# A state-space scan: decays in PSUM, one input product in four on GpSimd, rows of C by DMA, and adding up in 64x64 pieces

## The chip, the cores and the metric

The kernel runs on one core of one Trainium2 chip, as one launch. The metric is the device time of that launch in microseconds (us). The engines are TensorE (PE in the rows; its weight loads are PEld), VectorE (DVE), ScalarE (ACT), GpSimd (POOL) and SyncE (SP), which here only issues DMAs.

## The reference, cut to what matters

The reference is a four-layer network on images of 16 x 128 x 16 x 16. The change touches the mixer of layer 1, a selective state-space scan with D_INNER = 256 channels and D_STATE = 16 states, over 16 sequences of 256 positions:

```python
xc = silu(conv1d(xin) + conv_b)
xdbl = xc @ x_proj_w.T
dt, Bm, Cm = xdbl[..., :8], xdbl[..., 8:24], xdbl[..., 24:]
dt = softplus(dt @ dt_proj_w.T + dt_proj_b)
A = -exp(A_log)
def step(h, (dt_t, B_t, C_t, x_t)):
    dA = exp(dt_t[..., None] * A)
    h = dA * h + (dt_t * x_t)[..., None] * B_t[:, None, :]
    return h, einsum('bdn,bn->bd', h, C_t)
y = ys + xc * D
y = y * silu(z)
out = y @ out_proj_w.T
```

## The kernel before

The 4096 positions (16 sequences of 256) lie along the free dimension, the 256 channels as two halves h of 128 partitions. Three stages make the mixer; each is a block with one program per engine, ordered by semaphores alone, and a stage starts when the one before has ended.

**state_space_inputs (L538)** makes xc, gate, dt, dtx = dt * xc and the rows of B and C. TensorE projects, VectorE copies the result from PSUM to xd (L682): rows 0 to 7 are dt, 64 to 79 are B, 96 to 111 are C. VectorE then splits rows 64 to 127 of xd into three bfloat16 parts whose sum is the float32 value (L687 to L691: copy, subtract, copy, subtract, copy), and SP stacks the parts of B into m.bs and those of C into m.cs by six DMAs (L579 to L583), 48 rows each. Behind the split stand VectorE's two L697 (one per half); ScalarE's queue is the first half's L648, Exp of what the first L697 made (L653), the second half's L648, and so on, and the second L697 waits for the latter.

**state_space_scan (L707)** works through 8 chunks c of 512 positions and, in each, through the 16 states n: 128 steps t = 16 c + n, each on [128 partitions, 2 halves x 512]. A step is:

- TensorE, spread (L738): row n of B, and row n of C, is spread over all 128 partitions by a matmul of the selector m.pick with the stacked parts, into the PSUM banks b_bc and c_bc.
- ScalarE (L782): decay = exp(a * dt), one activation per half (L788), into SBUF; then a copy of c_bc to SBUF (L793), from where GpSimd reads it.
- VectorE (L805): input = dtx * b_bc into PSUM (L810), then the scan h = decay * h + input (L816), one instruction over both halves and both sequences of a chunk; the first element of each sequence has decay 0, cleared by GpSimd (L854).
- GpSimd (L844): hc = h * C in SBUF (L850).
- TensorE, add_up (L748): for each half a float32 matmul of the identity with hc, added up over n in two PSUM banks y_ps (L754). The last two of a chunk come in the next chunk's first two turns (L761).

TensorE's program is in order: spread n, add_up n - 2, spread n + 1, add_up n - 1, and so on. b_bc, c_bc, decay, h and hc have two buffers each, input has one. Behind n = 1 of the next chunk VectorE ends the chunk before: y + D * xc (L826, one instruction per half), a signal y_read, for which the first add_up of the chunk waits, and gate = gate * y (L830). SP has nothing in this stage but the clearing of old semaphores.

**state_space_output (L863)** is a matmul with the output weights, from the end of the scan on.

Of the kernel before, what the change touches and what calls it, by code (L numbers as in the profile page):

```python
# [23 lines left out]
P = 128  # L24
# [513 lines left out]
def state_space_inputs(nc, core, w, m):  # L538
# [3 lines left out]
    with stage(nc, core, "ssin", "in_w", "w_in", "cleared", "proj", "proj_out", "conved", "silu", "xproj", "xproj_out", "split",  # L542
               "stacked", "dt_mm", "dt_v", "dt_abs", "dt_exp", "dt_ln", "a_exp", "chain") as (s, buf):
# [22 lines left out]
        with nc.Block(no_gpsimd_drain=True) as block:  # L566
            @block.sync
            def _(sp):
                zero_last(core, sp)
                sp.dma_start(in_w[:, :], w["L1_in_wT"]).then_inc(s["in_w"], 16)  # L570
                sp.dma_start(dt_w[:, :], w["L1_dt_wT"]).then_inc(s["w_in"], 16)
                sp.dma_start(vecs[:, :, :], w["L1_vecs"]).then_inc(s["w_in"], 16)
                sp.dma_start(m.a[:, :, :], w["L1_A_log"]).then_inc(s["w_in"], 16)
                sp.dma_start(m.d[:, :], w["L1_D"]).then_inc(s["w_in"], 16)
                sp.dma_start(m.out_w[:, :, :], w["L1_out_wT"]).then_inc(s["w_in"], 16)
                sp.wait_ge(s["cleared"], 2)
                for at, lo, n in ((0, 0, DTR), (64, DTR, NS), (96, DTR + NS, NS)):
# [5 lines left out]
                sp.wait_ge(s["stacked"], 96)  # L583
# [84 lines left out]
            def _(dve):  # L668
# [18 lines left out]
                rest = xd[64:P, :]  # L687
                for q in range(3):
                    chain(dve.tensor_copy(parts[q][64:P, :], rest))
                    if q < 2:  # L690
                        chain(dve.tensor_tensor(rest, rest, parts[q][64:P, :], ALU.subtract))  # L691
                dve.sem_inc(s["split"], 3)
                for h in range(HALVES):
                    if h == 1:
                        dve.wait_ge(s["stacked"], 96)
# [11 lines left out]
def state_space_scan(nc, core, m):  # L707
# [3 lines left out]
    with stage(nc, core, "scan", "b_bc", "c_bc", "c_sb", "cleared", "decay", "input", "h", "hc", "summed", "y_read",  # L711
               "chain") as (s, buf):
# [4 lines left out]
        decay = [room_tm[:, u, :].rearrange("p (h b n) -> p h b n", h=HALVES, b=2) for u in range(2)]  # L717
        h_st = [room_cm[:, u, :].rearrange(half, h=HALVES) for u in range(2)]
        hc = [room_cm[:, 2 + u, :].rearrange(half, h=HALVES) for u in range(2)]
        c_sb = [buf(f"c{u}", [P, BANK]) for u in range(2)]  # L720
# [7 lines left out]
        b_bc, c_bc, y_ps = [bank(0), bank(1)], [bank(2), bank(3)], [bank(4), bank(5)]  # L728
        inp = core.ps[:, 6 * BANK:8 * BANK].rearrange(half, h=HALVES)

        with nc.Block(no_gpsimd_drain=True) as block:
# [3 lines left out]

            @block.tensor
            def _(pe):
                def spread(c, n):  # L738

                    t, u, later = c * NS + n, n % 2, (c is not first or n >= 2)  # L740
                    if later:
                        wait_turn(pe, s["input"], t - 1, core.passed)
                    pe.matmul(b_bc[u], m.pick[:, n, :], m.bs[:, chunk(c)], start=True, stop=True).then_inc(s["b_bc"], 1)  # L743
                    if later:
                        wait_turn(pe, s["c_sb"], t - 1, core.passed)
                    pe.matmul(c_bc[u], m.pick[:, n, :], m.cs[:, chunk(c)], start=True, stop=True).then_inc(s["c_bc"], 1)

                def add_up(c, n):  # L748

                    if n == 0 and c is not first:  # L750
                        pe.wait_ge(s["y_read"], c)
                    pe.wait_ge(s["hc"], c * NS + n + 1)
                    for h in range(HALVES):
                        last = pe.matmul(y_ps[h], core.ident[:, :], hc[n % 2][:, h, :], start=n == 0, stop=n == NS - 1)  # L754
                    last.then_inc(s["summed"], 1)

                def add_up_last(c, n):

                    pe.wait_ge(s["hc"], c * NS + n - 1)
                    for h in range(HALVES):  # L760
                        last = pe.matmul(y_ps[h], core.ident[:, :], hc[n][:, h, :], start=False, stop=n == 1)  # L761
                    last.then_inc(s["summed"], 1)


                first = 0
                for n in range(NS):
                    spread(first, n)
                    if n >= 2:
                        add_up(first, n - 2)
                with pe.Fori(1, NB) as c:  # L770
                    for n in range(NS):
                        spread(c, n)
                        if n >= 2:
                            add_up(c, n - 2)
                        else:
                            add_up_last(c, n)
                for n in range(2):
                    add_up_last(NB, n)

            @block.scalar  # L780
            def _(act):
                def step(c, n):  # L782
                    t, u, later = c * NS + n, n % 2, (c is not first or n >= 2)
                    if later:
# [5 lines left out]
                    if later:  # L790
                        act.wait_ge(s["hc"], t - 1)
                    act.wait_ge(s["c_bc"], t + 1)
                    act.activation(c_sb[u][:, :], c_bc[u], ACT.Copy).then_inc(s["c_sb"], 1)  # L793
# [10 lines left out]
            def _(dve):  # L804
                def step(c, n):  # L805
                    t, u, later = c * NS + n, n % 2, (c is not first or n >= 2)
                    dve.wait_ge(s["b_bc"], t + 1)
                    if c is not first or n:
                        dve.wait_ge(s["h"], t)
                    dve.tensor_tensor(inp, m.dtx[:, :, chunk(c)], over(b_bc[u], 1, HALVES), ALU.mult).then_inc(s["input"], 1)  # L810
                    dve.wait_ge(s["input"], t + 1)
                    dve.wait_ge(s["decay"], t + 1)
                    if later:
                        dve.wait_ge(s["hc"], t - 1)

                    dve.tensor_tensor_scan(h_st[u].rearrange("p h n -> p (h n)"),  # L816
                                           decay[u].rearrange("p h b n -> p (h b n)"),
                                           inp.rearrange("p h n -> p (h n)"), 0.0, ALU.mult, ALU.add)\
# [13 lines left out]
                first = 0  # L832
                for n in range(NS):
                    step(first, n)
                with dve.Fori(1, NB) as c:
                    for n in range(NS):
                        step(c, n)
                        if n == 1:
                            finish(c - 1, c * HALVES)
                finish(NB - 1, NB * HALVES)  # L840

            @block.gpsimd
            def _(pool):
                def step(c, n):  # L844
                    t, u, later = c * NS + n, n % 2, (c is not first or n >= 2)
                    if later:
                        pool.wait_ge(s["summed"], t - 1)
                    pool.wait_ge(s["c_sb"], t + 1)
                    pool.wait_ge(s["h"], t + 1)
                    pool.tensor_tensor(hc[u], h_st[u], over(c_sb[u][:, :], 1, HALVES), ALU.mult).then_inc(s["hc"], 1)  # L850

                first = 0
                for u in range(2):
                    pool.memset(decay[u][:, :, :, 0:1], 0.0).then_inc(s["cleared"], 1)  # L854
                for n in range(NS):
                    step(first, n)
                with pool.Fori(1, NB) as c:
                    for n in range(NS):
                        step(c, n)
# [27 lines left out]
def state_space(nc, core, w):  # L887

    with ExitStack() as ctx:
# [5 lines left out]
        m.bs, m.cs = buf("bs", [3 * NS, T], BF16), buf("cs", [3 * NS, T], BF16)  # L895
# [795 lines left out]
def metaformer(nc, w, out):  # L1691
    with ExitStack() as ctx:
# [15 lines left out]
        core.results = nc.dram_tensor("results", (LAYERS * 2 * T, C), F32).ap()  # L1708
        core.last_stage = (ExitStack(), {})
# [97 lines left out]
```

## Time and profile before

| | us |
|---|---|
| three runs: lowest, median, highest | 2250.95, 2252.32, 2252.86 |
| the profiled execution, its own time | 2252.44 |
| its span, first to last instruction | 2250.7 |
| of it the scan stage, 735.5 to 1237.6 | 502.1 |

The profile is one execution on the chip. A group of instructions is named by its line in the kernel, its engine and operation, and the tiles that it writes and reads (xn_tm, xn_cm and dt_room are old buffers that the scan uses again). Busy time says how long an engine was at work, "mean ns" how long one instruction took. In a timeline each row begins with the start in us from the span's start and the duration in us; behind "idle before" stands how long the engine had idled and who ended that. PEclk is the granted clock of TensorE as a share of 2.4 GHz.

### The profile page before, as it was taken

The numbers are of one execution on the slowest core, as the hardware profiler recorded it, in microseconds if no ns is written. First come the engines' busy times: TensorE is split into PE (matmuls) and PEld (weight loads), VectorE is DVE, ScalarE is ACT, GpSimd is POOL, SyncE is SP. The second block draws the span as 40 slices with busy tenths as digits, with TensorE's granted clock in tenths as the row PEclk, the third lists the DMA queues.
The fourth block names the chain that finished last, engine by engine and source line by source line (L and its number), as shares of the span: only waits on it lengthen the run. The fifth ranks groups of instructions, "written<-read, shape, count | busy, mean of one in ns | idle before, by whom it ended". The sixth has DMA issues, their size and how long they took to land. (4 is left out here: it accounts for less than half of the span.)

```text
span 2250.7 us, 30593 instructions
## 1 busy us (share of the span) xinstructions
PE 1500.4 (67%) x7272; PEld 1094.0 (49%) x7273; DVE 1366.6 (61%) x2894; ACT 863.9 (38%) x1737; POOL 874.7 (39%) x759
## 2 busy tenths in 40 slices
PE   4499950898075677766766331944329945899993
PEld 2388840798032222222222331944329942799993
DVE  4399972232877999999998770347503358542334
ACT  2288830343055544454444020412103313554441
POOL 1000027455010556566665055530655520371552
PEclk7599955899585899999999655976559976899996
DMA  4600021221201000000000111232112230311224
GB/s 162 257 1 1 0 103 51 67 65 50 74 9 14 0 1 0 0 0 0 0 0 0 67 55 30 63 101 77 42 57 70 65 91 14 118 51 36 68 68 115
DMA packets 108444, 114.94 MB, mean 51 GB/s; under 512 B 17114, under 2 KB 93503, under 8 KB 107760
## 3 DMA queue, kind: packets, MB, share of 16 engines
q1 hardware_dynamic: 90960, 83.49, 12.3%
q0 software_dynamic: 17408, 30.60, 4.2%
q8 instruction: 27, 0.44, 0.1%
q14 instruction: 49, 0.40, 0.1%
HBM read 59.35 MB, written 59.11 MB: 53 GB/s over the span
## 5 line engine op out<-in xcount | busy, mean ns | idle before, releaser
L1443 POOL DMA_INDIRECT results<-ex_y,ex_x x288 | 291.6, 1013 | 323.0 <-DVE ex_y L1406 206.7
L850 POOL TENSOR_TENSOR xn_cm<-xn_cm,scan_c 128x1024 f32<-128x1024 f32 x128 | 301.0, 2352 | 196.0 <-DVE xn_cm L816 194.7
L754 PE MATMUL ps<-xn_cm,ident 128*128 128x512 f32 x448 | 245.8, 675 | 128.3 <-POOL xn_cm L850 101.4
L1436 POOL DMA_INDIRECT slots<-ex_row,ex_idx x256 | 253.1, 989 | 183.9 <-issue 126.9
L1236 ACT ACTIVATE ex_hid<-ps,ex_w_all 128x256 f32<-128x256 f32 x416 | 174.6, 471 | 340.9 <-PE ps L1136 340.0
L816 DVE TENSOR_TENSOR_SCAN xn_cm<-xn_tm,ps 128x1024 f32<-128x1024 f32 x128 | 292.6, 2286 | 5.8 <-ACT xn_tm L788 0.8
L1147 PEld LDWEIGHTS ps<-ex_w_all,ex_hid 128*128 128x128 f32 x2304 | 278.5, 192 | 6.5
L1147 PE MATMUL ps<-ex_w_all,ex_hid 128*128 x2304 | 280.5, 275 | 0.0
L1136 PE MATMUL ps<-ex_xT,ex_w 128*128 128x256 f32 x1152 | 277.4, 384 | 0.7 <-DVE ex_xT L1392 0.7
L1136 PEld LDWEIGHTS ps<-ex_xT,ex_w 128*128 128x128 f32 x1152 | 211.2, 193 | 24.4 <-DVE ex_xT L1392 1.0
L754 PEld LDWEIGHTS ps<-xn_cm,ident 128*128 128x128 f32 x448 | 82.2, 204 | 247.5 <-POOL xn_cm L850 146.5
L788 ACT ACTIVATE xn_tm<-ss_dt_room,ss_a 128x510 f32 (+1 forms) x256 | 170.7, 714 | 71.8 <-DVE xn_cm L816 71.6
L478 PE MATMUL ps<-inv_pad,inv_diag 128*128 128x256 f32 x768 | 173.9, 387 | 4.1 <-ACT inv_diag L460 3.9
L1130 PE MATMUL ps<-ident,ex_x 128*128 128x128 f32 x304 | 59.9, 280 | 171.5 <-DMA ex_x<-slots 171.0
L810 DVE TENSOR_TENSOR ps<-ss_dtx,ps 128x1024 f32<-128x1024 f32 x128 | 157.2, 1228 | 15.0 <-PE ps L743 1.8
L460 ACT ACTIVATE inv_diag<-ident,inv_tap 128x128 f32<-128x128 f32 x384 | 153.8, 402 | 26.1 <-PE ps L478 7.1
L478 PEld LDWEIGHTS ps<-inv_pad,inv_diag 128*128 128x128 f32 x768 | 145.4, 190 | 31.7 <-ACT inv_diag L460 5.1
L1406 DVE TENSOR_TENSOR ex_y<-ps,ex_w_all 128x256 f32<-128x256 f32 x104 | 44.2, 425 | 190.3 <-PE ps L1147 190.3
L1392 DVE COPY ex_xT<-ps 128x256 f32<-128x256 f32 x152 | 63.6, 418 | 149.4 <-PE ps L1130 149.4
L517 DVE SCALAR_TENSOR_TENSOR inv_acc<-inv_pad,inv_tap,inv_acc 128x256 f32<-128x256 f32 x384 | 152.8, 479 | 0.0
L793 ACT ACTIVATE scan_c<-ps 128x512 f32<-128x512 f32 x128 | 76.4, 597 | 171.3 <-POOL xn_cm L850 124.0
L242 PE MATMUL ps<-ident,xn_tm 128*128 128x128 f32 x128 | 34.3, 460 | 149.2 <-DVE xn_tm L226 149.2
(369 smaller groups left out, 1958.8 us busy)
## 6 DMA issues: line engine op xcount, KB each, us to landing
ex_x<-slots SPq DMA_DIRECT2D x152, 129.0 KB, 2.3
slots<-fill SPq DMA_DIRECT2D x18, 924.5 KB, 14.3
ex_row<-results SPq DMA_DIRECT2D x32, 512.0 KB, 7.1
ex_w_all<-in_L_experts SPq DMA_DIRECT2D x24, 578.0 KB, 8.3
results<-ex_y,ex_x POOLq DMA_INDIRECT x288, 2.3
results<-fill SPq DMA_DIRECT2D x4, 1024.0 KB, 26.1
slots<-ex_row,ex_idx POOLq DMA_INDIRECT x256, 2.4
ex_w_all<-in_L_experts SPq DMA_DIRECT2D x8, 512.0 KB, 7.4
```

What stands on the lines that cost most here:

```text
L460: act.activation(diag[n % DIAGS][:, :], core.ident[:, :], ACT.Copy, scale=tap[u][:, k:k + 1])\
L478: pe.matmul(prod(u).rearrange(square, y=SIDE), diag[n % DIAGS][:, :], window(u, k), start=k == 0, stop=k == PE_TAPS - 1).then_inc(s["diag_ ...
L754: last = pe.matmul(y_ps[h], core.ident[:, :], hc[n % 2][:, h, :], start=n == 0, stop=n == NS - 1)
L788: last = act.activation(decay[u][:, h, :, 1:HW], src[:, :, 1:HW], ACT.Exp, scale=m.a[:, h, n:n + 1])
L810: dve.tensor_tensor(inp, m.dtx[:, :, chunk(c)], over(b_bc[u], 1, HALVES), ALU.mult).then_inc(s["input"], 1)
L816: dve.tensor_tensor_scan(h_st[u].rearrange("p h n -> p (h n)"), decay[u].rearrange("p h b n -> p (h b n)"), inp.rearrange("p h n -> p (h n ...
L850: pool.tensor_tensor(hc[u], h_st[u], over(c_sb[u][:, :], 1, HALVES), ALU.mult).then_inc(s["hc"], 1)
L1136: last = pe.matmul(h_ps[u % 2][:, f, :], w1(w1buf[u % 2], f), xT[u % 2][:, :], start=True, stop=True)
L1147: last = pe.matmul(y_ps[u % 2][:, t, :], hid[u % 2][:, f, t * P:(t + 1) * P], of(e, at, at + C), start=f == 0, stop=f == FT - 1)
L1236: act.activation(hid[u % 2][:, f, :], h_ps[u % 2][:, f, :], act_fn, bias=of(e, B1 + f, B1 + f + 1) if bias else 0.0).then_inc(s["act"], 1)
L1436: pool.indirect_dma_start(core.slots, bass.IndirectOffsetOnAxis(ap=idx[:, k, j:j + 1], axis=0), row[k][:, j, :], None, bounds_check=ROWS - ...
L1443: pool.indirect_dma_start(core.results, bass.IndirectOffsetOnAxis(ap=xbuf[v][:, t, C:C + 1].bitcast(I32), axis=0), ybuf[v][:, t, :], None, ...
```

## The change

In the inputs stage SP stores the float32 rows of B and C in a DRAM tensor core.bc (two stores), and VectorE may subtract in place only when they have landed; only B is split and stacked (three DMAs). In the scan:

- decay lies in PSUM, input in SBUF with two buffers; VectorE clears the first decays.
- the input of every step with n % 4 = 3 is made by GpSimd, from a row of B that SP loads from core.bc, spread over 128 partitions by the DMA; the other 96 as before. GpSimd makes the input of step n + 2 ahead of its product for step n, at n % 4 = 1.
- the rows of C come by DMA as well, spread over 128 partitions, in four buffers; c_bc, ScalarE's copy and the matmul that spread C go.
- h has four buffers.
- each add_up is four float32 matmuls of 64x64 pieces of the identity: rows r, columns o of the array, for half 1 with the two column halves exchanged, so that y_ps holds half 1 with its 64-row parts exchanged.
- the sum y + D * xc is accordingly four instructions of 64 partitions in place of two of 128.
- some waits become instructions of their own (wait_turn).

```diff
 (inputs stage, SP)
+                sp.wait_ge(s["xproj_out"], NB)
+                for q in range(2):
+                    sp.dma_start(core.bc[q * NS:(q + 1) * NS, :], xd[64 + 32 * q:64 + 32 * q + NS, :]).then_inc(s["bc_out"], 16)
+                sp.wait_ge(s["bc_out"], 32)
                 sp.wait_ge(s["split"], 3)
                 for q in range(3):
                     sp.dma_start(m.bs[q * NS:(q + 1) * NS, :], parts[q][64:64 + NS, :]).then_inc(s["stacked"], 16)
-                    sp.dma_start(m.cs[q * NS:(q + 1) * NS, :], parts[q][96:96 + NS, :]).then_inc(s["stacked"], 16)
 (inputs stage, VectorE)
-                rest = xd[64:P, :]
+                rest = xd[64:64 + NS, :]
                 for q in range(3):
-                    chain(dve.tensor_copy(parts[q][64:P, :], rest))
+                    chain(dve.tensor_copy(parts[q][64:64 + NS, :], rest))
+                    if q == 0:
+                        dve.wait_ge(s["bc_out"], 32)
                     if q < 2:
-                        chain(dve.tensor_tensor(rest, rest, parts[q][64:P, :], ALU.subtract))
+                        chain(dve.tensor_tensor(rest, rest, parts[q][64:64 + NS, :], ALU.subtract))
 (scan, buffers)
+    EVERY, DEEP = 4, 4
+    Q = P // 2
+        c_row = [room_tm[:, q // 2, q % 2 * BANK:(q % 2 + 1) * BANK] for q in range(DEEP)]
+        inp = [room_tm[:, 2 + u, :].rearrange(half, h=HALVES) for u in range(2)]
+        decay = [core.ps[:, 2 * u * BANK:(2 * u + 2) * BANK].rearrange("p (h b n) -> p h b n", h=HALVES, b=2)
+                 for u in range(2)]
+        b_bc, y_ps = [bank(4), bank(5)], [bank(6), bank(7)]
 (scan, SP)
+                def load_c(c, n):
+                    if c is not first or n >= DEEP:
+                        sp.wait_ge(s["hc"], c * NS + n - DEEP + 1)
+                    sp.dma_start(c_row[n % DEEP], core.bc[NS + n, chunk(c)].partition_broadcast(P)).then_inc(c_in[n % DEEP], 16)
+                def load_b(c, n):
+                    k = n // EVERY
+                    if c is not first or k >= 2:
+                        sp.wait_ge(s["input_p"], pool_step(c, n) - 1)
+                    sp.dma_start(b_row[k % 2][:, :], core.bc[n, chunk(c)].partition_broadcast(P)).then_inc(b_in[k % 2], 16)
+                def loads(c):
+                    for n in range(NS):
+                        if n % EVERY == 0:
+                            load_b(c, n + EVERY - 1)
+                        load_c(c, n)
 (scan, TensorE)
+                    if by_pool(n):
+                        return
...
+                def quarters(rows, start, stop):
+                    for h in range(HALVES):
+                        for q in range(2):
+                            r, o = q * Q, (q ^ h) * Q
+                            last = pe.matmul(y_ps[h][o:o + Q, :], core.ident[r:r + Q, r:r + Q], rows[r:r + Q, h, :],
+                                             start=start, stop=stop)
+                    last.then_inc(s["summed"], 1)
 (scan, ScalarE)
-                    act.activation(c_sb[u][:, :], c_bc[u], ACT.Copy).then_inc(s["c_sb"], 1)
 (scan, VectorE)
+                    if by_pool(n):
+                        dve.wait_ge(s["input_p"], pool_step(c, n) + 1)
+                    else:
...
+                        dve.tensor_tensor(inp[u], m.dtx[:, :, chunk(c)], over(b_bc[(n - n // EVERY) % 2], 1, HALVES), ALU.mult)\
+                            .then_inc(s["input"], 1)
...
-                        x = m.xc[:, h, chunk(c)]
-                        dve.scalar_tensor_tensor(x, x, m.d[:, h:h + 1], y_ps[h], ALU.mult, ALU.add).then_inc(s["chain"], 1)
+                        for q in range(2):
+                            r, o = q * Q, (q ^ h) * Q
+                            x = m.xc[r:r + Q, h, chunk(c)]
+                            dve.scalar_tensor_tensor(x, x, m.d[r:r + Q, h:h + 1], y_ps[h][o:o + Q, :], ALU.mult, ALU.add)\
+                                .then_inc(s["chain"], 1)
 (scan, GpSimd)
+                def make_input(c, n):
+                    k = n // EVERY
+                    pool.wait_ge(b_in[k % 2], (c * (NS // EVERY // 2) + k // 2) * 16 + 16)
+                    if c is not first or n >= 2:
+                        wait_turn(pool, s["h"], c * NS + n - 1, core.passed)
+                    pool.tensor_tensor(inp[n % 2], m.dtx[:, :, chunk(c)], over(b_row[k % 2][:, :], 1, HALVES), ALU.mult)\
+                        .then_inc(s["input_p"], 1)
+                def steps(c):
+                    for n in range(NS):
+                        if n % EVERY == 1:
+                            make_input(c, n + 2)
+                        weigh(c, n)
```

weigh is the old product of GpSimd (L850), which now reads c_row and one of four h.

## Rows read from the trace of the kernel before

**Rows 1.** Busy time by stretch: stretch; length, PE, PEld, DVE, ACT, POOL busy; PEclk; DMA.

```profile
735.50:1237.60 502.10, 350.83 (x768) 107.71 (x768) 475.34 (x280) 247.49 (x385) 301.18 (x130) 0.93 0.00 0
```

**Rows 2.** Groups of instructions by line, scan stage.

```profile
L850 POOL TENSOR_TENSOR xn_cm<-xn_cm,scan_c 128x1024 f32<-128x1024 f32 x128 | 301.0, 2352 | 196.0 <-DVE xn_cm L816 194.7 <-PE ps L754 1.3
L816 DVE TENSOR_TENSOR_SCAN xn_cm<-xn_tm,ps 128x1024 f32<-128x1024 f32 x128 | 292.6, 2286 | 5.8 <-ACT xn_tm L788 0.8
...
L788 ACT ACTIVATE xn_tm<-ss_dt_room,ss_a 128x510 f32 (+1 forms) x256 | 170.7, 714 | 71.8 <-DVE xn_cm L816 71.6
L810 DVE TENSOR_TENSOR ps<-ss_dtx,ps 128x1024 f32<-128x1024 f32 x128 | 157.2, 1228 | 15.0 <-PE ps L743 1.8 <-DVE xn_cm L816 1.5
```

**Rows 3.** Timeline of one steady step (start, duration, ...), 1000.3 to 1004.7 us.

```profile
1000.33 1.23 DVE L810 TENSOR_TENSOR ps<-ss_dtx,ps 128x1024 f32<-128x1024 f32 x1
...
1000.37 2.35 POOL L850 TENSOR_TENSOR xn_cm<-xn_cm,scan_c 128x1024 f32<-128x1024 f32 x1 [1.30 <-DVE xn_cm L816]
...
1001.59 2.29 DVE L816 TENSOR_TENSOR_SCAN xn_cm<-xn_tm,ps 128x1024 f32<-128x1024 f32 x1
...
1002.78 1.98 PE L754 MATMUL ps<-xn_cm,ident 128*128 128x512 f32 x4 [1.14 <-POOL xn_cm L850]
...
1003.31 0.19 PEld L754 LDWEIGHTS ps<-xn_cm,ident 128*128 128x128 f32 x1 [0.24 <-issue]
1003.74 0.19 PEld L754 LDWEIGHTS ps<-xn_cm,ident 128*128 128x128 f32 x1 [0.24 <-issue]
1003.98 1.23 DVE L810 TENSOR_TENSOR ps<-ss_dtx,ps 128x1024 f32<-128x1024 f32 x1
...
1004.69 0.39 PE L743 MATMUL ps<-ss_bs,ss_pick 48*128 x1
```

**Rows 4.** Timeline of the first end of a chunk, 803 to 807 us.

```profile
803.32 1.38 DVE L826 SCALAR_TENSOR_TENSOR ss_xc<-ss_xc,ss_d,ps 128x512 f32 x2
...
803.54 2.35 POOL L850 TENSOR_TENSOR xn_cm<-xn_cm,scan_c 128x1024 f32<-128x1024 f32 x1 [1.30 <-DVE xn_cm L816]
...
804.81 3.78 PE L754 MATMUL ps<-xn_cm,ident 128*128 128x512 f32 x4 [3.83 <-DVEq L828]
804.93 2.04 DVE L830 TENSOR_TENSOR ss_gate<-ss_gate,ss_xc  x1 [0.23 <-DVE ss_xc L826]
...
806.90 1.22 DVE L810 TENSOR_TENSOR ps<-ss_dtx,ps 128x1024 f32<-128x1024 f32 x1
```

**Rows 5.** Timeline of TensorE near the scan's start.

```profile
743.11 3.78 PE L754 MATMUL ps<-xn_cm,ident 128*128 128x512 f32 x4 [3.74 <-POOL xn_cm L850]
746.83 0.60 PE L743 MATMUL ps<-ss_bs,ss_pick 48*128 48x512 bf16 x1
```

**Rows 6.** Busy time by stretch around the first end of a chunk.

```profile
752.50:800.50 48.00, 34.68 (x84) 10.99 (x84) 45.99 (x27) 26.21 (x42) 30.35 (x14) 1.00 0.00 1
...
804.80:813.50 8.70, 8.69 (x11) 2.60 (x12) 8.40 (x5) 1.98 (x4) 3.44 (x2) 0.50 0.00 0
```

**Rows 7.** Timeline of the inputs stage, 682 to 716 us.

```profile
682.49 2.29 DVE L689 CAST ss_dtx<-xn_tm 64x4096 bf16<-64x4096 f32 x1
...
698.43 0.62 SPq L581 DMA_DIRECT2D ss_bs<-ss_dtx  x1
698.51 4.43 DVE L697 SCALAR_TENSOR_TENSOR xn_cm<-ss_dt_room 128x4096 f32<-128x4096 f32 x1 [0.16 <-DVE ss_dtx L689]
...
701.51 1.26 SPq L581 DMA_DIRECT2D ss_bs<-ss_dtx  x1
...
702.97 3.62 ACT L653 ACTIVATE xn_cm<-xn_cm 128x4096 f32<-128x4096 f32 x1 [6.72 <-DVE xn_cm L697]
...
711.32 4.43 DVE L697 SCALAR_TENSOR_TENSOR ss_dtx<-ss_dt_room 128x4096 f32<-128x4096 f32 x1 [8.39 <-ACT ss_dt_room L648]
```

**Rows 8.** DMA issues: tiles, queue, operation, count, KB each, median us to landing.

```profile
ss_bs<-ss_dtx SPq DMA_DIRECT2D x3, 128.0 KB, 4.8
...
ssin_in_w<-in_L_in_wT SPq DMA_DIRECT2D x1, 256.0 KB, 2.6
```

More of the change, by code:

```diff
@@ L707, in state_space_scan @@
 def state_space_scan(nc, core, m):
-    with stage(nc, core, "scan", "b_bc", "c_bc", "c_sb", "cleared", "decay", "input", "h", "hc", "summed", "y_read",
-               "chain") as (s, buf):
+    EVERY, DEEP = 4, 4
+    Q = P // 2
+    BY_DVE = NS - NS // EVERY
+    with stage(nc, core, "scan", "b_bc", "cleared", "decay", "input", "input_p", "h", "hc", "summed", "y_read",
+               "chain", *(f"c_in{q}" for q in range(DEEP)), "b_in0", "b_in1") as (s, buf):
         room_tm = core.xn_tm[:, :, :].rearrange("p j c -> p (j c)").rearrange("p (q n) -> p q n", q=4)
@@ L734, in _ @@
                 zero_last(core, sp)
+                def load_c(c, n):
[12 more added lines that the diff above has]
+                        load_c(c, n)
+                first = 0
+                loads(first)
+                with sp.Fori(1, NB) as c:
+                    loads(c)
+                for q in range(DEEP):
+                    sp.wait_ge(c_in[q], NB * NS // DEEP * 16)
+                for u in range(2):
+                    sp.wait_ge(b_in[u], NB * NS // EVERY // 2 * 16)
             @block.tensor
@@ new lines, in spread @@
+                    d = dve_step(c, n)
+                    if c is not first or n >= 2:
+                        wait_turn(pe, s["input"], d - 1, core.passed)
+                    pe.matmul(b_bc[(n - n // EVERY) % 2], m.pick[:, n, :], m.bs[:, chunk(c)], start=True, stop=True)\
+                        .then_inc(s["b_bc"], 1)
+                def quarters(rows, start, stop):
[5 more added lines that the diff above has]
+                    last.then_inc(s["summed"], 1)
@@ L748, in add_up @@
                 def add_up(c, n):
                     if n == 0 and c is not first:
[L751 to L755, printed above, removed]
-                def add_up_last(c, n):
[L759 to L762, printed above, removed]
+                        wait_turn(pe, s["y_read"], c, core.passed)
@@ new lines, in add_up @@
+                    if c is not first:
+                        wait_turn(pe, s["hc"], c * NS + n + 1, core.passed)
+                    else:
+                        pe.wait_ge(s["hc"], n + 1)
+                    quarters(hc[n % 2], n == 0, n == NS - 1)
+                def add_up_last(c, n):
+                    if c is not NB:
+                        wait_turn(pe, s["hc"], c * NS + n - 1, core.passed)
+                    else:
+                        pe.wait_ge(s["hc"], NB * NS + n - 1)
+                    quarters(hc[n], False, n == 1)
@@ L805, in step @@
                 def step(c, n):
[L806 to L811, printed above, removed]
+                    t, u = c * NS + n, n % 2
+                    if by_pool(n):
+                        dve.wait_ge(s["input_p"], pool_step(c, n) + 1)
+                    else:
+                        d = dve_step(c, n)
+                        dve.wait_ge(s["b_bc"], d + 1)
+                        if n % EVERY == 0 and (c is not first or n):
+                            wait_turn(dve, s["h"], t - 1, core.passed)
+                        dve.tensor_tensor(inp[u], m.dtx[:, :, chunk(c)], over(b_bc[(n - n // EVERY) % 2], 1, HALVES), ALU.mult)\
+                            .then_inc(s["input"], 1)
+                        dve.wait_ge(s["input"], d + 1)
                     dve.wait_ge(s["decay"], t + 1)
-                    if later:
-                        dve.wait_ge(s["hc"], t - 1)
-                    dve.tensor_tensor_scan(h_st[u].rearrange("p h n -> p (h n)"),
+                    if c is not first or n >= DEEP:
+                        dve.wait_ge(s["hc"], t - DEEP + 1)
+                    dve.tensor_tensor_scan(h_st[n % DEEP].rearrange("p h n -> p (h n)"),
                                            decay[u].rearrange("p h b n -> p (h b n)"),
-                                           inp.rearrange("p h n -> p (h n)"), 0.0, ALU.mult, ALU.add)\
+                                           inp[u].rearrange("p h n -> p (h n)"), 0.0, ALU.mult, ALU.add)\
                         .then_inc(s["h"], 1)
@@ L832, in _ @@
                 first = 0
+                for u in range(2):
+                    dve.memset(decay[u][:, :, :, 0:1], 0.0).then_inc(s["cleared"], 1)
+                dve.wait_ge(s["cleared"], 2)
                 for n in range(NS):
```

64 lines of the change are left out of this document (30 added, 34 removed).

## The prediction

> **What bounds the kernel now.** I read the busy time by stretch first, then the groups of instructions by line, then the timeline of one step, of one chunk's end, and of the stage that prepares the inputs. The change lies in the scan stage, 735.5 to 1237.6 us, and in one wait ahead of it. In the scan VectorE is busy 475.3 of 502.1 us [rows 1]; GpSimd, TensorE and ScalarE all idle for 30% of it or more. Each of the 128 steps needs on VectorE one product (L810, 1.228 us) and one scan (L816, 2.286 us), on GpSimd one product with C (L850, 2.352 us), and on ScalarE two exponentials of 0.714 us [rows 2]. The timeline shows the beat: product at 1000.33, scan at 1001.59, next product at 1003.98, so 3.65 us a step and 14.62 for four, of which 0.14 a step are gaps [rows 3]. So VectorE sets the end of this stage, and the question is what sets it when VectorE is relieved. All sums below go against the profiled execution, 2252.44 us (span 2250.7); the median of the runs is 2252.32, which is the same.
>
> **VectorE: what leaves.** Every fourth product leaves it: four steps become 3 x 1.228 + 4 x 2.286 = 12.83 us, and with gaps of some 0.07 behind a scan and 0.03 behind a product, 13.12. I take product and scan at their old prices: each still reads one operand in PSUM and one in SBUF, only swapped, and L826, which also reads one of each and writes SBUF, takes 1.38 us for two of 512 elements [rows 4], 0.08 each over half an L810, which I read as the fixed part of an instruction. If nothing else came to matter the four steps would gain 1.50 us.
>
> **The chain that closes instead.** Call the step with n%4 = 1 step 1. When scan 1 ends, GpSimd starts the input product of step 3 ahead of its product with C for step 1, and TensorE's order is spread 2, add-up 0, (no spread 3), add-up 1, spread 4. So product 4 of VectorE waits for spread 4, which stands behind add-up 1, which waits for both GpSimd products. From the end of scan 1: 0.14 until GpSimd starts (scan ends 1003.88, and before it 1000.23 against a start at 1000.37) + 2.35 + about 0.05 between (bounds: nothing, and that 0.14) + 2.35 + 0.05 to TensorE (1002.72 to 1002.78) + the add-up A + the spread + 0.04. VectorE's cover for this is one product and two scans, 1.23 + 4.57 + 0.13 = 5.93 us. Behind it product 4, scan 4, product 5 and scan 5 take 7.19 and bring the next step 1. Before, the same kind of chain (one GpSimd product, add-up, spread: 0.14 + 2.35 + 0.05 + 1.91 + 0.39) had two steps, 7.3 us, of cover.
>
> **What A is.** An add-up before is four MATMUL records, 0.43 us apart at full clock (the loads at 1003.31 and 1003.74), and the next spread starts 1.91 after the first of them (1002.78 to 1004.69) [rows 3]: 4 x 0.43 + 0.19. At the low clock it is 3.72 (743.11 to 746.83), 4 x 0.86 + 0.28, and the spread takes 0.60 in place of 0.39 [rows 3, 5]. Four 64x64 pieces are eight records. No row before shows two pieces of the array at work at once, so A is bounded by two record times (all four side by side) and eight (one after another). I take two. The Trainium skill, TensorEngine Tiling (Array Packing), Key Properties, says that different tiles can run LdWeights and Matmul in parallel; by it A would be the two record times, and no row here shows it yet.
>
> **Which clock.** This is where I choose. At each chunk's end TensorE idles 3.83 us (to 804.81) and the granted clock falls from 1.00 to 0.50, that is from 2.4 to 1.2 GHz; it came back after 8.7 us in which TensorE was busy without a gap [rows 4, 6]. In the new order GpSimd gives four results at a spacing of about 2.4 us and then one input product, so that after add-up 4 TensorE has no work for about 2.4 + 2.4 + 1.2 - A - spread, 3.4 us or more, once in every four steps. Between, at the low clock, add-ups 1 to 3 and their spreads keep it busy for some 7 us; should the clock come back there, the next idle time stands behind it. The stage starts at the low clock too [rows 5]. So I price the chain at the low clock: A = 2 x 0.86 + 0.28 = 2.00, and the chain is 0.14 + 2.35 + 0.05 + 2.35 + 0.05 + 2.00 + 0.60 + 0.04 = 7.58. That is 1.65 over its cover. Four steps: 7.58 + 7.19 = 14.77 against 14.62 before: the relief of VectorE is gone.
>
> **End of a chunk.** The sum y + D*x is now four instructions of 64 rows where it was two of 128; each still has 512 elements, so each keeps its 0.69 (half of that is the lower bound): 2.76. The gating product L830 reads two SBUF operands: it started at 804.93, GpSimd's product ended at 803.54 + 2.35 = 805.89, and L830 ended at 806.97, so it got through 1.08 behind it [rows 4]. Now GpSimd is busy until 4.89 after scan 1 (two products), so the gating ends at about 5.97. Before, the next product came at 806.90, 3.58 after the first sum's start; less the usual gap an end of chunk cost 3.4, and it now costs 5.9. In that group the chain of 7.58 is hidden behind 5.9 + 5.93. A chunk: 3 x 14.77 + 13.12 + 5.9 = 63.3; before 4 x 14.62 + 3.4 = 61.9. Seven chunks +9.8, the first, without such an end, 4 x 0.15 = +0.6, the last end 2 x 0.69 = +1.4. Sum of the scan **+11.8**.
>
> **The inputs stage.** VectorE now waits, between the first copy of the split and the subtraction, until 512 KB in two stores from 16 partitions each have landed in DRAM. Copy 682.49 to 684.78 [rows 7]. SP needs 0.6 to 1.3 for an issue [rows 7], and 128 KB from 16 partitions landed in 4.8 us with six such transfers in flight [rows 8]; I take 5 from the second issue at about 683.3, so 688.3 and a stall of 3.5 to 4 (bounds 0.5, if they land in the 2.6 us of the 256 KB load, and 9, at twice the 4.8). Behind that wait stand the rest of the split and L697 at 698.51, for which ScalarE waited 6.7 us with its Exp and, in its queue, the second half's L648, for which the second L697 waited 8.4 us [rows 7]: all of it moves. **+4**. The three stacking stores that go were beside that work; the three left still land ahead of the second L697. Nothing.
>
> **At nothing.** ScalarE loses its copy, and its two exponentials (1.43) keep under one scan (2.29), so the decay in PSUM is never late unless it took half as long again. The 160 row loads go to SP, which has no other work here: five issues of 0.6 to 1.3 us a group of 14 [rows 7], each 256 KB; a load of that size and shape landed in 2.6 us [rows 8], and four buffers leave some 10 us from a GpSimd product's end to the next use. SP takes them in order, so a late one would hold the following ones and with them GpSimd. The first C row competes with the first scan's end 5 us into the stage: 0 to 1. The two clearings move from GpSimd to VectorE while ScalarE loads its table: nothing.
>
> Sum: 2252.4 + 11.8 + 4 = 2268.
>
> **Rivals.** (1) Same overlap, but the clock at full in add-up 1 (the end on the other side). Place: add-up 1 and spread 4; price: A = 2 x 0.43 + 0.19 = 1.05 and 0.39, a chain of 6.42, 0.49 over its cover, four steps 13.61, a chunk 3 x 13.61 + 19.0 = 59.8. Seven times -2.1, first chunk -4.0, +1.4, +4: 2239. It decides where the chain falls under 7.43, that is A + spread under 2.45 us; the price per group then beats 14.62, and with the chunk ends and the inputs stage the whole is faster below 1.95. For it: 1.1 us of idle in each step left the clock at 1.00 over 48 us [rows 3, 6]; against it: the idle of 3.4 us or more in each group. (2) The pieces do not run side by side, so the change does not do what it says. The two records of one product use the same piece, the second must wait for the first, and if records start in order only neighbours of two products overlap: five record times. TensorE: Matmul & The Clock Gate in the Trainium skill, Part 3, The mechanism, has matmuls in strict order in start and end, which speaks for this. Then A is 5 x 0.86 + 0.28 = 4.58 at the low clock, the chain 10.16, four steps 17.35; 25 such groups x 2.73 + 7 + 5.4 gives 2333; with the clock up for a quarter of the groups 2316; eight in a row, which keep TensorE busy and so the clock up, about the same. (3) Row loads late: beyond some 10 us of landing each further us adds up to one to each of 32 groups, so 2300 at 11; against it the 2.6 us. (4) Chain wholly covered: VectorE's own 13.12, 3 x 13.12 + 19.0 = 58.4 a chunk, 2227.
>
> **Chances.** Forecast 0.37 (its own range 2256 to 2281: the inputs stall from 0.5 to 9, the gaps, and the half price of the 64-row sums). Rival 1 0.33, rival 2 0.20, rival 3 0.05, rival 4 0.05. A measurement of this kernel tells about 0.2%, 4.5 us, from no change. Faster takes rivals 4 and most of 1: 0.36; about 0.08 of rival 1 and of the forecast's low end falls within 0.2%; the rest, 0.56, is slower. The range leaves out rival 4, the upper half of 2 and of 3: 2235 to 2315.
>
> **Right or wrong in the profile after.** L810's successor shows x96 and an idle time ahead of it released by TensorE's spread, about 1.65 us at n = 4, 8, 12; the add-up's span in the timeline shows 2.0 (low clock), 1.05 (full) or over 2.3; the granted clock of the stage shows near 0.5; L830 near 3 us; L691 late by 4. If VectorE's product at n%4 = 0 follows its scan without a wait, the chain was wrong; if the wait names GpSimd or a DMA, the loads were.

## The result and the profile after

The changed kernel takes 2269.52 us (median of four runs, 2267.81 to 2270.66) against 2252.03 for the kernel before beside it (2250.95 to 2252.86): 1.0077 of it, interval 1.006 to 1.0095. It is slower by some 17 us. The profiled execution of it took 2267.81 us (span 2266.1).

First the busy time by stretch, the scan stage, which now begins some 5 us later (columns as in [rows 1], then GB/s):

```profile
740.60:1257.80 517.20, 273.04 (x1120) 48.89 (x1120) 443.26 (x266) 167.31 (x257) 372.88 (x160) 0.59 0.30 81
```

VectorE is busy 443 of 517 us, where it was busy 475 of 502 [rows 1]: it has 32 us less work and the stage is longer all the same. The granted clock is 0.59 where it was 0.93. The groups of instructions by line (735.5 to 1256 us, so without the last L896) say where the idle time of VectorE went:

```profile
L804 PE MATMUL ps<-xn_cm,ident 64*64 64x512 f32 x1024 | 231.5, 997 | 238.2 <-POOL xn_cm L929 190.1 <-DVEq L894 48.0
...
L872 DVE TENSOR_TENSOR xn_tm<-ss_dtx,ps 128x1024 f32<-128x1024 f32 x96 | 115.4, 1203 | 47.8 <-PE ps L796 47.8
...
L891 DVE SCALAR_TENSOR_TENSOR ss_xc<-ss_xc,ss_d,ps 64x512 f32 (+1 forms) x32 | 23.7, 741 | 6.6 <-PE ps L804 5.8
L896 DVE TENSOR_TENSOR ss_gate<-ss_gate,ss_xc x7 | 19.6, 2798 | 1.6 <-DVE ss_xc L891 1.6
```

The product (L872, before L810 in [rows 2]) runs 96 times in place of 128, and it now waits 47.8 us in all for TensorE's spread (L796), where it waited 1.8 [rows 2]. The view of waits counts them: 25 times, 2.3 us at the longest. One of the 25 is the first product of the scan (0.54); the other 24 stand at products with n % 4 = 0 and last 1.87 to 2.31 us, 1.97 on average.

```profile
DVE xn_tm L872 <- PE ps L796: 47.8, 25, 2.3
```

The timeline of one group of four shows the chain (L919 is GpSimd's input product, L929 its product with C, L804 the add-up in eight records, L796 the spread):

```profile
1034.76 2.35 POOL L919 TENSOR_TENSOR xn_tm<-ss_dtx,scan_b 128x1024 f32<-128x1024 f32 x1 [1.34 <-DVE xn_cm L879]
1035.88 4.47 DVE L879 TENSOR_TENSOR_SCAN scan_h<-ps,xn_tm 128x1024 f32<-128x1024 f32 x2 [0.19 <-DVE xn_tm L872]
1037.07 2.34 POOL L929 TENSOR_TENSOR xn_cm<-xn_cm,xn_tm 128x1024 f32<-128x1024 f32 x1
...
1039.56 1.99 PE L804 MATMUL ps<-xn_cm,ident 64*64 64x512 f32 x8 [4.01 <-POOL xn_cm L929]
...
1041.47 0.61 PE L796 MATMUL ps<-ss_bs,ss_pick 48*128 x1
...
1042.23 1.22 DVE L872 TENSOR_TENSOR xn_tm<-ss_dtx,ps 128x1024 f32<-128x1024 f32 x1 [1.88 <-PE ps L796]
...
1044.24 1.09 PE L804 MATMUL ps<-xn_cm,ident 64*64 64x512 f32 x8
...
1048.50 1.99 PE L804 MATMUL ps<-xn_cm,ident 64*64 64x512 f32 x8 [2.85 <-POOL xn_cm L929]
...
1049.71 2.35 POOL L919 TENSOR_TENSOR xn_tm<-ss_dtx,scan_b 128x1024 f32<-128x1024 f32 x1 [1.35 <-DVE xn_cm L879]
```

Scan 1 began at 1032.29 and ended 2.29 later, at 1034.58. From there it is 7.65 us to product 4 at 1042.23, and that product stood ready 1.88 us earlier. One group is 1034.76 to 1049.71, 14.95 us, against 14.62 before. The add-up takes 1.99 in this chain, 1.09 at 1044.24, after add-ups and spreads without a gap since 1039.56, and 1.99 again behind 2.85 us of idle time: within this group the clock rises to its full level and falls back. Not every group does that: from 921.5 to 978.5 us the granted clock is 0.50 throughout.

A chunk's end (L891 the sums, L896 the gating product, to compare with [rows 4]):

```profile
1000.57 3.06 DVE L891 SCALAR_TENSOR_TENSOR ss_xc<-ss_xc,ss_d,ps 64x512 f32 x4
...
1003.23 2.34 POOL L929 TENSOR_TENSOR xn_cm<-xn_cm,xn_tm 128x1024 f32<-128x1024 f32 x1
1003.86 2.79 DVE L896 TENSOR_TENSOR ss_gate<-ss_gate,ss_xc  x1 [0.23 <-DVE ss_xc L891]
...
1006.58 1.21 DVE L872 TENSOR_TENSOR xn_tm<-ss_dtx,ps 128x1024 f32<-128x1024 f32 x1
```

From the first sum to the next product it is 6.0 us where it was 3.6. GpSimd's second product ends at 1005.57 and the gating product 1.08 later, at 1006.65. The stage that prepares the inputs (L692 the split's copy, L696 its subtraction, L702 the old L697 of [rows 7]):

```profile
683.71 0.82 SPq L581 DMA_DIRECT2D bc<-xn_tm  x2
683.72 2.28 DVE L692 CAST ss_dtx<-xn_tm 16x4096 bf16<-16x4096 f32 x1
...
690.22 4.42 DVE L696 TENSOR_TENSOR xn_tm<-xn_tm,ss_dtx 16x4096 f32<-16x4096 f32 x1 [4.22 <-DMA bc<-xn_tm]
...
703.89 4.42 DVE L702 SCALAR_TENSOR_TENSOR xn_cm<-ss_dt_room 128x4096 f32<-128x4096 f32 x1 [0.17 <-DVE ss_dtx L692]
```

From the start of the copy to that of L702 it is 20.17 us; before it was 16.02 [rows 7]. The row loads are no brake (the DMA issues: KB each, median us to landing):

```profile
xn_tm<-bc SPq DMA_DIRECT2D x128, 256.0 KB, 3.3
scan_b<-bc SPq DMA_DIRECT2D x32, 256.0 KB, 4.4
```

### The profile page after: what moved, and what is told of

Read it like the earlier page. It is cut to its first block and busy times, and to the rows that moved or that the text cites. A ratio compares the mean times of both kernels' runs of the same rounds, so it can differ in the third digit from the quotient of the medians.

```text
span 2266.1 us, 31857 instructions
## 1 busy us (share of the span) xinstructions
PE 1418.8 (63%) x7624; PEld 1032.4 (46%) x7625; DVE 1333.7 (59%) x2880; ACT 783.0 (35%) x1609; POOL 947.0 (42%) x789
## 5 line engine op out<-in xcount | busy, mean ns | idle before, releaser
L804 PE MATMUL ps<-xn_cm,ident 64*64 64x512 f32 x1024 | 231.5, 997 | 238.2 <-POOL xn_cm L929 190.1
L850 ACT ACTIVATE ps<-ss_dt_room,ss_a 128x510 f32 (+1 forms) x256 | 166.0, 680 | 334.9 <-DVE xn_cm L879 194.9
L929 POOL TENSOR_TENSOR xn_cm<-xn_cm,xn_tm 128x1024 f32<-128x1024 f32 x64 | 150.2, 2346 | 166.8 <-DMA xn_tm<-bc 111.4
L804 PEld LDWEIGHTS ps<-xn_cm,ident 64*64 64x64 f32 x1024 | 39.4, 190 | 322.0 <-issue 280.8
L929 POOL TENSOR_TENSOR xn_cm<-scan_h,xn_tm 128x1024 f32<-128x1024 f32 x64 | 150.0, 2351 | 33.6 <-DVE scan_h L879 33.5
L879 DVE TENSOR_TENSOR_SCAN xn_cm<-ps,xn_tm 128x1024 f32<-128x1024 f32 x64 | 146.6, 2291 | 11.9 <-DVE xn_tm L872 10.9
L879 DVE TENSOR_TENSOR_SCAN scan_h<-ps,xn_tm 128x1024 f32<-128x1024 f32 x64 | 143.1, 2277 | 5.5 <-DVE xn_tm L872 5.4
L872 DVE TENSOR_TENSOR xn_tm<-ss_dtx,ps 128x1024 f32<-128x1024 f32 x96 | 115.4, 1203 | 47.8 <-PE ps L796 47.8
```

The lines of the kernel that those rows point to most:

```text
L804: last = pe.matmul(y_ps[h][o:o + Q, :], core.ident[r:r + Q, r:r + Q], rows[r:r + Q, h, :], start=start, stop=stop)
L879: dve.tensor_tensor_scan(h_st[n % DEEP].rearrange("p h n -> p (h n)"), decay[u].rearrange("p h b n -> p (h b n)"), inp[u].rearrange("p h n ...
L929: pool.tensor_tensor(hc[n % 2], h_st[n % DEEP], over(c_row[n % DEEP], 1, HALVES), ALU.mult)\
```

## The experiments

Kernels whose expectations were written together ran on one chip and share the runs of the kernel before: e1 to e4 (before: 2253.7), e5 to e8 (2252.66), e9 and c3 (2252.14). Where an expectation counts experiments, the first is e1 and the third e3. Edits are to the changed kernel unless it is said otherwise.

### e1 and e7: take the spreads out from behind the add-ups

The chain exists because TensorE works in order and the spread for product 4 stands behind add-up 1. But the turn of step 3 has no spread of its own and the bank is long free. e1 issues the spread of step 4 there, ahead of add-up 1 (the last chunk, written out behind the loop, is left out here):

```diff
-spread(c, n)
+if n % EVERY == EVERY - 1:
+    if n < NS - 1:
+        spread(c, n + 1)
+    elif not last:
+        spread(c + 1, 0)
+elif n % EVERY or (c is first and n == 0):
+    spread(c, n)
```

> TensorE's program issues the spread of B for the steps with n%4 = 0 in the empty turn before, ahead of the add-up for which it stood in line; nothing else is changed. Theory (the chain GpSimd input product, GpSimd product, add-up, spread closes on VectorE's product at n%4 = 0): that product follows its scan without a wait, the 47.8 us that VectorE idles ahead of its products fall under 5, and the time falls by some 45 us to about 2225, faster than before. Rival (the row loads or GpSimd itself bound the group of four steps): the wait only changes its name, and the time stays within 10 us of 2269.

Measured: 2233.0 us, 0.9909 of before (0.9894 to 0.9924). The waits for the spread fall from 47.8 us to 12.1, not under 5 as expected. The timeline says what the 8 us beyond the expectation are:

```profile
1031.44 1.20 DVE L882 TENSOR_TENSOR xn_tm<-ss_dtx,ps 128x1024 f32<-128x1024 f32 x1
...
1034.96 0.61 PE L796 MATMUL ps<-ss_bs,ss_pick 48*128 x1
...
1035.60 1.22 DVE L882 TENSOR_TENSOR xn_tm<-ss_dtx,ps 128x1024 f32<-128x1024 f32 x1 [0.47 <-PE ps L796]
```

Product 4 (1031.44) no longer waits; product 5 now does, 0.47, since its spread stands behind add-up 2. A group is 13.64 us. e7 moves that one too:

```diff
-spread(c, n)
+if c is first and n < 2:
+    spread(c, n)
+if n % EVERY == EVERY - 1:
+    for a in (1, 2):
+        if n < NS - 1:
+            spread(c, n + a)
+        elif not last:
+            spread(c + 1, a - 1)
+elif n % EVERY == 1:
+    spread(c, n + 1)
```

The spread of step 6 comes one turn earlier too, into the place that is left.

> As the first experiment, but both VectorE spreads that follow a GpSimd product (those of steps n and n + 1, n a multiple of four) are issued in TensorE's empty turn, ahead of the add-ups of steps n - 3 and n - 2. In the first experiment the chain at step n was gone, but step n + 1 waited 0.47 us for its spread. Theory (the chain through the add-ups at the low clock is all that the change loses in the steps): the 31 waits of 0.47 go as well, a group of four comes to 13.1 us and the time to about 2233 - 15 = 2218 us. Rival (a second limit stands right behind it, GpSimd's rate or ScalarE's): the time stays within 5 us of 2233.

Measured: 2220.17 us (2218.15 to 2223.47), 0.9863 of before (0.9847 to 0.9879). Of the waits only the scan's first product is left (0.5 us), and a group is 12.96 us:

```profile
991.45 2.35 POOL L932 TENSOR_TENSOR xn_tm<-ss_dtx,scan_b 128x1024 f32<-128x1024 f32 x1 [1.35 <-DVE xn_cm L892]
...
1004.41 2.35 POOL L932 TENSOR_TENSOR xn_tm<-ss_dtx,scan_b 128x1024 f32<-128x1024 f32 x1 [1.24 <-DVE xn_cm L892]
```

Against the changed kernel that is 49.4 us, and its waits were 47.8. So the chain is all that the change lost in the steps, and the order on TensorE's queue is its cause: spreads alone were moved. The prediction's rival 4, the chain wholly covered, had 2227.

### e2 and e8: whole add-ups, with the chain and without it

Whole 128x128 add-ups and two sums of 128 rows, as before the change, with the rest of the change kept:

```diff
-for q in range(2):
-    r, o = q * Q, (q ^ h) * Q
-    last = pe.matmul(y_ps[h][o:o + Q, :], core.ident[r:r + Q, r:r + Q], rows[r:r + Q, h, :],
-                     start=start, stop=stop)
+last = pe.matmul(y_ps[h], core.ident[:, :], rows[:, h, :], start=start, stop=stop)
```

> The changed kernel with the add-up as two 128x128 matmuls and the end of a chunk as two sums of 128 rows, as before. Theory (A, the time from the add-up's first record to the next spread, is in the chain): at the low clock A becomes 3.7 in place of 1.9 and each group of four steps 1.8 us longer, less 1.5 us per end of a chunk: about 2300, and 2255 to 2300 if the clock stays up for part of it. Rival (the pieces run one after another and cost TensorE time): whole add-ups are faster than the changed kernel by 20 us or more, 2250 or below.

Measured: 2298.45 us, 1.0185 of before (1.0165 to 1.0205), as expected. The chain again, with a longer link:

```profile
1039.76 3.75 PE L802 MATMUL ps<-xn_cm,ident 128*128 128x512 f32 x4 [3.10 <-POOL xn_cm L923]
...
1044.20 1.22 DVE L869 TENSOR_TENSOR xn_tm<-ss_dtx,ps 128x1024 f32<-128x1024 f32 x1 [3.65 <-PE ps L796]
```

3.75 in place of 1.99, and a wait of 3.65 in place of 1.88: what the add-up takes goes one for one into the wait. The four pieces, then, are worth 29 us while the chain stands, their dearer ends of chunks paid. e8 is e7 and e2 together:

> The order of e7 with whole 128x128 add-ups and two sums of 128 rows at the end of a chunk in place of pieces and four sums. Theory: with the add-up off the chain, the pieces have nothing left to give, and the two sums are shorter by some 1.7 us and the end of a chunk by up to 2.5 us, so 8 x 2.5 = 20 us less than e7, about 2200 us. Rival: at the low clock four whole add-ups of 3.75 us are 15 us, more than VectorE's 13.1 in a group; if the clock stays low TensorE becomes the bound and the time is at or above 2260 us.

Measured: 2206.32 us (2205.2 to 2208.8), 0.98 of before (0.9784 to 0.9817), 13.9 less than e7 and 6 over the expectation. Without the chain the pieces, with the four sums that go with them, are a cost. The missing 6 us show at the ends of chunks:

```profile
959.02 6.65 PE L802 MATMUL ps<-xn_cm,ident 128*128 128x512 f32 x8 [3.35 <-POOL xn_cm L936]
...
962.93 2.35 POOL L936 TENSOR_TENSOR xn_cm<-scan_h,xn_tm 128x1024 f32<-128x1024 f32 x1 [1.75 <-PE ps L802]
...
968.05 1.41 DVE L899 SCALAR_TENSOR_TENSOR ss_xc<-ss_xc,ss_d,ps 128x512 f32 x2 [1.01 <-PE ps L802]
968.23 2.35 POOL L926 TENSOR_TENSOR xn_tm<-ss_dtx,scan_b 128x1024 f32<-128x1024 f32 x1
...
969.68 1.99 DVE L903 TENSOR_TENSOR ss_gate<-ss_gate,ss_xc  x1 [0.23 <-DVE ss_xc L899]
...
970.54 3.33 POOL L936 TENSOR_TENSOR xn_cm<-xn_cm,xn_tm 128x1024 f32<-128x1024 f32 x1
971.59 1.21 DVE L882 TENSOR_TENSOR xn_tm<-ss_dtx,ps 128x1024 f32<-128x1024 f32 x1
```

The end is 3.54 us from the first sum to the next product in place of 6.0, but the sums wait first, 1.01 here and 10.8 us in the whole stage (7.1 of it at the scan's last end) against 4.9 in e7, all at the last end: two whole add-ups in a row take 6.65, the first at the low clock, GpSimd waits 1.75 for its buffer behind them, and the chunk's last add-up comes late. The granted clock of the stage is 0.87 here, with TensorE busy 323 of 458 us, and 0.66 in e7, with 265 of 473.

### e3 and e9: hold the clock up

Idle 128x128 matmuls into a bank that nothing reads, ahead of the add-up of each step with n % 4 = 1, from the second chunk on; eight in e3, two in e9:

```diff
+wait_turn(pe, s["input"], d - 1, core.passed)
+for _ in range(8):
+    pe.matmul(b_bc[(n + 1 - (n + 1) // EVERY) % 2], core.ident[:, :], m.dtx[:, 0, chunk(c)], start=True, stop=True)
 add_up(c, n - 2)
```

> The changed kernel with eight idle matmuls (identity by a constant tile, into a bank of the spread that nobody reads) ahead of each add-up with n%4 = 1, from the second chunk on, so that TensorE does not idle there. Theory (the clock sets A): the granted clock of the scan goes from 0.59 to 0.9 or more, the add-up and spread of that chain fall from 1.9 + 0.6 to 1.1 + 0.4, the wait ahead of the product at n%4 = 0 from 1.9 to some 0.7 us, and the time to about 2240 to 2245. Rival (the clock is not what matters, or the added matmuls stand in the way): 2265 or slower.

Measured: 2354.53 us, 1.0448 of before (1.0432 to 1.0464). The expectation failed, and the run says nothing of the clock's price, because eight were too many:

```profile
1017.49 9.27 PE L836 MATMUL ps<-ss_dtx,ident 128*128 x16
...
1026.69 1.09 PE L804 MATMUL ps<-xn_cm,ident 64*64 64x512 f32 x8
...
1028.45 1.22 DVE L880 TENSOR_TENSOR xn_tm<-ss_dtx,ps 128x1024 f32<-128x1024 f32 x1 [6.08 <-PE ps L796]
```

The add-up behind them runs at the full clock (1.09), but starts 5.2 us after GpSimd's result (1021.4). In e9 the eight are two:

> The third experiment with two idle 128x128 matmuls in place of eight ahead of the add-up of each step n with n % 4 = 1, so that they end (2 x 1.71 us at the low clock, from about 2.0 us after scan 1 starts its successor) before GpSimd's product of that step does. The idle matmuls write to a bank that nothing reads before the next spread; the output is the reference's. Theory (the low clock is what the chain exceeds its cover by): the clock is up, or rises within the add-up, in about those 25 groups, and each wait shrinks from 1.9-2.3 to 1.0-1.3 us, about 2245 us. Rival A (so little work does not bring the clock up in time): add-up 1.99 and spread 0.61 stay, 2265 to 2272. Rival B (the idle matmuls still end late): above 2275.

Measured: 2251.62 us (2249.49 to 2255.18), 1.0001 of before (0.9992 to 1.001): 18 us under the changed kernel, between the theory and rival A. Where the clock held, the chain came out as at the full clock:

```profile
1010.78 1.98 PE L836 MATMUL ps<-ss_dtx,ident 128*128 x4
...
1015.75 1.09 PE L804 MATMUL ps<-xn_cm,ident 64*64 64x512 f32 x8 [2.99 <-POOL xn_cm L937]
...
1017.31 1.22 DVE L880 TENSOR_TENSOR xn_tm<-ss_dtx,ps 128x1024 f32<-128x1024 f32 x1 [0.76 <-PE ps L796]
```

All 25 waits together are 27.8 us here. The first chunk, which has no idle matmuls, keeps its four waits of 1.97 to 2.18. Of the 20 behind idle matmuls 18 last 0.76 to 1.10 us, and two, 1.88 and 1.89, are as at the low clock: those groups did not hold it. What follows: the low clock is about 1.1 us of each 1.9, and the rest of the wait is there at the full clock too.

### e5: GpSimd's order turned

```diff
-if n % EVERY == 1:
-    make_input(c, n + 2)
 weigh(c, n)
+if n % EVERY == 1:
+    make_input(c, n + 2)
```

> GpSimd's order in a group turned around: the product with C of step 1 ahead of the input product of step 3. Theory: the chain from scan 1 to the spread of step 4 then holds one GpSimd product, 5.3 us, within its cover of 5.8, so the wait of 1.9 to 2.3 us ahead of the product of step 4 goes; but scan 3 now waits for its input until about 5.0 us after scan 1, where VectorE would be there at 3.7, so some 1.3 us of wait come in its place. A group of four comes to about 14.4 us in place of 14.95, the time to about 2257 us (2250 to 2265). Rival (the order does not matter, GpSimd's rate sets the group): 2269.

Measured: 2256.4 us (2252.95 to 2257.5), 1.0016 of before (1.0006 to 1.0025), as the theory had it. Product 4 no longer waits; the wait has moved to scan 3:

```profile
1012.15 2.36 POOL L929 TENSOR_TENSOR xn_cm<-xn_cm,xn_tm 128x1024 f32<-128x1024 f32 x1 [1.24 <-DVE xn_cm L879]
...
1014.47 2.34 POOL L919 TENSOR_TENSOR xn_tm<-ss_dtx,scan_b 128x1024 f32<-128x1024 f32 x1
...
1017.11 2.29 DVE L879 TENSOR_TENSOR_SCAN scan_h<-ps,xn_tm 128x1024 f32<-128x1024 f32 x1 [1.45 <-ACT ps L850]
...
1019.32 1.19 DVE L872 TENSOR_TENSOR xn_tm<-ss_dtx,ps 128x1024 f32<-128x1024 f32 x1
```

This row is to be read with care: it names ScalarE (L850), whose instructions then running are for the step after, while the input that scan 3 reads is GpSimd's of 1014.47 to 1016.81. Of the 25 such waits the profile puts 16 to GpSimd and 9 to ScalarE, 34.8 us in all, 1.39 each where 1.3 was expected.

### e6: the pieces alone, in the kernel before

The kernel before with its add-ups in four pieces and four sums at a chunk's end, nothing else:

> The kernel before with one part of the change alone: add-ups in four 64x64 pieces, and four sums of 64 rows at the end of a chunk. Theory: in the kernel before nothing waits for the add-ups in the steps, so the pieces gain nothing there and the four sums cost: about +0.7 us in each of seven chunk ends and +1.4 at the last, 2259 us, 1.003 of before. Rival (the pieces are worth something by themselves, as the faster add-up ends the last one of a chunk sooner): 2245 or less.

Measured: 2259.96 us (2258.59 to 2260.66), 1.0033 of before (1.002 to 1.0045), as expected: no wait of VectorE's in the steps there has to do with the add-up, so shorter add-ups are worth nothing, and the ends of chunks cost. One such end:

```profile
803.19 3.06 DVE L841 SCALAR_TENSOR_TENSOR ss_xc<-ss_xc,ss_d,ps 64x512 f32 x4
...
803.41 2.34 POOL L866 TENSOR_TENSOR xn_cm<-xn_cm,scan_c 128x1024 f32<-128x1024 f32 x1 [1.30 <-DVE xn_cm L829]
806.47 1.23 DVE L846 TENSOR_TENSOR ss_gate<-ss_gate,ss_xc  x1 [0.23 <-DVE ss_xc L841]
```

Here GpSimd is done (805.75) before the gating product starts, and that product takes 1.23; behind two GpSimd products it took 2.79.

### e4 and c3: the wait for the stores, and the parts together

e4 writes the split's subtraction to another buffer, so that it need not wait for the two stores that read the old one:

```diff
-if q == 0:
-    dve.wait_ge(s["bc_out"], 32)
 if q < 2:
-    chain(dve.tensor_tensor(rest, rest, parts[q][64:64 + NS, :], ALU.subtract))
+    left = core.xn_cm[64:64 + NS, :]
+    chain(dve.tensor_tensor(left, rest, parts[q][64:64 + NS, :], ALU.subtract))
+    rest = left
```

> The changed kernel with the subtraction of the split written to another tile, so that VectorE does not wait for the two stores of B and C. Theory (the wait of 4.2 us in the inputs stage moves all that stands behind it): 4 us less, about 2265.5, and the scan stage unchanged. Rival (the wait is covered further down, by ScalarE's queue): no change, 2269.

Measured: 2265.74 us (2263.92 to 2267.33), 1.0051 of before (1.0037 to 1.0065), 3.8 less than the changed kernel; copy to L702 is 15.99 us again. c3 is e8 with this edit:

> The parts that paid, together: VectorE spreads in the empty turn (e7), whole add-ups with two sums (e8), and the split's subtraction written to another buffer so that it does not wait for the stores (e4). If the parts add up: 2206 - 4 = 2202 us, 0.978 of before. If the store wait is hidden by something else in this order: 2206.

Measured: 2203.75 us (2202.81 to 2205.2), 0.9789 of before (0.9776 to 0.9803): 2.6 less than e8, so most of the 4 us add up. It is the fastest kernel of this study, 2.1% under the kernel before and 2.9% under the changed one.

## Why the prediction came out as it did

The predicted 2268 stands against 2269.5. The main step held, and it is shown, not only argued.

- **The chain.** Mechanism and order were as predicted: waits at products of n % 4 = 0, released by the spread. There are 24, not 25, as nothing follows the last group of the last chunk, and from the second chunk on they stand at n = 8, 12 and 0. The sign "n = 4, 8, 12" forgot what the prediction's own sum has, that the end of a chunk hides the one at n = 4. The length was 7.65 us for 7.58, with errors that nearly cancel: the add-up was shorter than priced, and the three hand-overs between engines took 0.18, 0.15 and 0.15 us where 0.14, 0.05 and 0.04 were assumed. The wait was 1.88 for 1.65, mainly since product and scans gave 5.77 of cover, not 5.93. A group took 14.95 for 14.77. e1 and e7 take the chain away by order alone and get back what the waits cost.
- **The pieces.** Two record times was the choice. From the add-up's first record to the next spread, which is how the prediction defined A, it took 1.91 at the low clock (1039.56 to 1041.47) and 1.03 at the full one (1044.24 to 1045.27), for 2.00 and 1.05. Busy time of L804 in stretches of 0.1 us shows how many records run at once:

```profile
1039.80:1039.90 0.10, 0.10 (x4) 0.06 (x4) 0.50 0.00 0
...
1040.50:1040.60 0.10, 0.10 (x8) 0.00 (x0) 0.50 0.33 103
...
1041.20:1041.30 0.10, 0.10 (x4) 0.00 (x0) 0.50 0.65 61
```

  Four run together, then the other four. Rival 2, five record times from a strict order, did not happen. What spoke for it was strict order of start and end (the Trainium skill, TensorE: Matmul & The Clock Gate, Part 3, The mechanism), read for the two records of each matmul one behind the other. That reading gives five record times, these rows show two, and the measurement decides. Which record belongs to which matmul is not in the rows, so whether the order fails or only this reading of it stays open. These rows agree with tiles that work in parallel (the Trainium skill, TensorEngine Tiling (Array Packing), Key Properties).
- **The clock.** The price at the low clock was right for the add-up that counts, but the sign "near 0.5 in the stage" was off: it was 0.59, as the clock came up for a few us in some groups (1.00 at 1044.24) and not in others (0.50 from 921.5 to 978.5). TensorE idled twice in the group shown, 4.01 and 2.85 us, where the prediction had one such stretch. Rival 1 was wrong about this kernel and right about the mechanism: e9 measured 0.76 of wait at the full clock where it had 0.49.
- **End of a chunk.** 6.0 us for 5.9. Inside it, the four 64-row sums take 3.06 for 2.76. The 0.69 was half of a pair's 1.38; one record took 0.74 before (median of L826) and takes 0.75 now (median of L891). And the gating product ends 1.08 behind GpSimd's second product, as before the change [rows 4].
- **Inputs stage.** +4.15 for +4; the stall itself is 4.22 for 3.5 to 4, and e4 gets 3.8 back.
- **At nothing.** The row loads landed in 3.3 and 4.4 us. The first one was 1.5 us late, not 0 to 1 (GpSimd started at 747.58, 1.69 after scan 0). VectorE felt it once: the first wait of the chain is 2.31 us, the next two 1.97 and 1.96.
- **The sum.** It is closer than its terms. The scan, 516.9 us from its first to its last instruction for 502.0, came out at +14.9 for +11.8, mostly 24 waits of 1.97 in place of 25 of 1.65, 6 us, less 2.4 for products that now take 1.203 in place of 1.228. With the inputs stage that is +19; in the profiled executions 1.2 more was lost ahead of the change and 4.8 won back behind the scan, in stages that no line of the change touches. What makes those differ is not known. That the sum came within 2 us is in part luck.

Two limits of the prediction: it took TensorE's order as given and so did not see that one moved spread turns the change into a gain, and it took the pieces as part of the relief, where without the chain they and the four sums cost 14 us.

## What to carry to other kernels

When work is moved off the bounding engine, write out the new chain through every in-order queue and hold it against its cover: here one product less on VectorE was worth 1.7 us a group (14.62 to 12.96), and a spread queued behind an unrelated add-up took 2.0 (14.95 against 12.96). A matmul whose inputs and bank have long been ready belongs ahead of one that waits for another engine; that reordering alone took the time from 1.0077 to 0.9863 of before. A part that pays only while a chain stands (the pieces) is to be measured again once the chain is gone.

## What the runs showed of the hardware

A 64-row sum of 512 elements takes 0.75 us and one of 128 rows 0.74 (medians of L891 in the changed kernel and of L826 before): half the rows save nothing. In a row four of 64 took 3.06 and two of 128 took 1.38 and 1.41. The gating product, which reads two SBUF operands, and GpSimd's products take turns: it needs 1.23 us with GpSimd idle (e6), ends 1.08 behind GpSimd in the changed kernel, and in e8, where it ended at 971.67, 1.09 behind one GpSimd product, GpSimd's next product took 3.33 us in place of 2.35. VectorE's scans and products with one operand in PSUM show no such thing beside GpSimd: 2.29 and 1.20 us in the changed kernel's group. The Trainium skill, SBUF — State Buffer, section SBUF: two separate sides, describes this as an exclusive lock on a port pair that the two share, and the traces agree.
